# A sandwich block of self-attention, cross-attention, MLP and routed experts: a written-out opening in place of the general loop's first two turns

### What does this kernel compute?

```python
def attn_block(x):                                   # 16 heads of 8, weights shared by all sequences
    q, k, v = split(layer_norm(x, ln1_g, ln1_b) @ c_attn_w + c_attn_b)
    h = x + causal_softmax(q @ k.T / sqrt(8)) @ v @ attn_proj_w + attn_proj_b
    q = layer_norm(h, lnx_g, lnx_b) @ q_attn_w + q_attn_b
    k, v = split(enc @ x_kv_w + x_kv_b)              # one encoder sequence for all 32
    h = h + softmax(q @ k.T / sqrt(8) + tril2_mask + scorer) @ v @ x_proj_w + x_proj_b
    return h + gelu(layer_norm(h, ln2_g, ln2_b) @ fc_w + fc_b) @ mlp_proj_w + mlp_proj_b

def moe(x):                                          # one shared and eight routed experts, top 2
    return shared_swiglu(x) + sum(gate_e * swiglu_e(x) for e in top2(softmax(x @ gate_w + gate_b)))

x = x + layernorm(attn_block(layernorm(x)))
x = x + layernorm(moe(layernorm(x)))
```

### Which lines change?

The first turns of the loop (-2 and -1) are gone; their work is written out per engine, ahead of a loop that starts at turn 0. The loads are in four groups with semaphores of their own (first, next, the rest, late), and each engine waits for a group where it uses it. The statistics of pair 0 come ahead of the weights. The key operands of pairs 0 and 1 are copied by ScalarE's DMA queue while the query operands go by the SyncE queue; the values' projection goes to bank 1. The parts of the encoder's keys are copied, and the second operand slots' constants and most masks made, after the queries and keys of pairs 0 and 1. TensorE waits for the encoder's key copies and all weights only ahead of turn 1. In turn 0 the maxima scores of pair 1 are in the first attention phase, beside pair 0's transposed scores, and the second phase is left out.

```diff
...
-        def load_setup(eng, half):
-
-            jobs = [(w[:], s) for w, s in wide]
...
-            for o, i in jobs[half::2]:
-                eng.dma_start(o, i).then_inc(loaded.sem, 16)
-            return len(jobs)
...
+        first_sp = [(wqkv[:], c_attn_w), column(G1, ln1_g), column(B1, ln1_b)]
+        first_act = half_columns(BQ, c_attn_b[0:D]) + half_columns(BK, c_attn_b[D:2 * D])
+        next_sp = [(enc_tm[:], enc[0].rearrange("(k p) f -> p k f", p=128)), (wxkv[:], x_kv_w), (wxq0[:], q_attn_w),
+                   (key_bias[:], scorer), spread(bo, attn_proj_b, D), spread(bxo, x_proj_b, D)]
+        next_sp += output_rows(wo, attn_proj_w)
+        values_sp = output_columns(BV, c_attn_b[2 * D:3 * D])
+        next_act = half_columns(BXK, x_kv_b[0:D]) + half_columns(BXQ, q_attn_b)
+        next_act += [column(GX, lnx_g), column(BX, lnx_b), (b2[0:NE, :], rb2), (b2[NE:NE + 1, :], sb2)]
+        wide_sp = [(w1[:, 0:NE, :], rw1.rearrange("e p n -> p e n")), (w1[:, NE, :], sw1[0]),
+                   (w2[:, 0:NE, :], rw2.rearrange("e p n -> p e n")), (w2[:, NE, :], sw2[0]),
+                   (wfc[:], fc_w), (wmlp[:], mlp_proj_w.rearrange("(c p) n -> p c n", p=128))]
+        wide_sp += output_rows(wxo, x_proj_w)
+        narrow_sp = output_columns(BXV, x_kv_b[D:2 * D])
+        narrow_sp += [(wgate[:], gate_w), column(G2, ln2_g), column(B2, ln2_b), (bfc[:], fc_b.rearrange("(c p) -> p c", p=128)),
+                      spread(bmlp, mlp_proj_b, D), spread(bgate, gate_b, NE)]
+        late_sp = [(b1[:, 0:NE, :], rb1.rearrange("e (a p) -> p e a", p=128)),
+                   (b1[:, NE, :], sb1.rearrange("o (a p) -> p (o a)", p=128))]
+        FIRST = 16 * (len(first_sp) + len(first_act))
+        NEXT = 16 * (len(next_sp) + len(values_sp) + len(next_act))
+        ALL = 16 * (len(wide_sp) + len(narrow_sp))
+        LATE = 16 * len(late_sp)
...
             load_x(0)
-            LOADS.append(load_setup(sp, 0))
+            load(sp, first_sp, loaded_first)
+            load(sp, next_sp, loaded_next)
+            load_x(1)
+            load(sp, values_sp, loaded_next)
+            operand(sa, q_rows, q_parts, QPARTS, sa.qhi, sa.qmid, sa.qlo, sa.q_dma, 0, 0)
+            load(sp, wide_sp, loaded)
+            operand(sa, q_rows, q_parts, QPARTS, sa.qhi, sa.qmid, sa.qlo, sa.q_dma, 1, 1)
+            load_x(2)
+            max_rows(sa, 0, 0)
             sp.wait_ge(padded.sem, PADS)
             sp.wait_ge(made.sem, XK_PARTS)
...
+            load(sp, narrow_sp, loaded)
+            sp.wait_ge(filled.sem, XQ_FILLED)
+            program(body, 0, 1)
+            load(sp, late_sp, loaded_late)
+            program(body, 1, PAIRS + 3)
...
-            program(body)
+            identities()
+            rstd_x(0)
+            query_masks()
+            pool.wait_ge(shaped.sem, SHAPED[0])
+            for hh in range(2):
+                own = slice(HALF * hh + 32, HALF * hh + 64)
+                fill(k_op[own, 1].bitcast(F32), pair_of_bf16(0xBF80BF80))
+                pool.wait_ge(filled.sem, FILLED[0])
+            assert FILLED[0] == K1_FILLED
+            rstd_x(1)
+            pool.wait_ge(loaded_next.sem, NEXT)
+            add_bias(yb_tm, y_tm, bo, y_ready.done(0), sa.h.before(0), yb_ready)
+            low_part(qr, q_parts, sa.qr, sa.qmid, sa.qlo, sa.q_dma, 1)
+            low_part(kr, k_parts, sa.kr, sa.kmid, sa.klo, sa.k_dma, 1)
+            pool.wait_ge(*sa.klo.done(1))
+            for hh in range(2):
+                own = slice(HALF * hh + 32, HALF * hh + 64)
+                fill(xq_op[own].bitcast(F32), pair_of_bf16(0x3F803F80))
+                pool.wait_ge(filled.sem, FILLED[0])
+            assert FILLED[0] == XQ_FILLED
+            other_masks()
+            program(body, 0, 2)
+            pool.wait_ge(loaded.sem, ALL)
+            program(body, 2, PAIRS + 3)
...
+            def keys_out(j, par):
+                for made_part, n in ((sa.khi, 0), (sa.kmid, 1), (sa.klo, 2)):
+                    act.wait_ge(*made_part.done(j))
+                    for hh in range(2):
+                        rows = k_rows(sa, par, hh, SLOTS)
+                        for slot in range(6):
+                            if KPARTS[slot] == n:
+                                act.dma_start(rows[slot * HD:(slot + 1) * HD, :, :],
+                                              k_parts[HALF * hh:HALF * hh + HALF, n, :]).then_inc(sa.k_dma.sem, 16)
+            def projected(j):
+                copy_out(ps[:, 2, :], xT[:], sa.xT_ps.done(j), sa.v_ps.before(j), sa.xT_sb,
+                         cols[:, B1:B1 + 1], cols[:, G1:G1 + 1])
+                high_part(3, qf, q_parts, cols[:, BQS:BQS + 1], SCALE, sa.q_ps, sa.qr, sa.q_dma, sa.qf, sa.qhi, j)
+                high_part(2, kf, k_parts, cols[:, BK:BK + 1], 1.0, sa.k_ps, sa.kr, sa.k_dma, sa.kf, sa.khi, j)
+            norm_y(0)
+            norm_x(0)
+            act.wait_ge(loaded_first.sem, FIRST)
+            act.wait_ge(made.sem, MADE_QK)
+            projected(0)
+            act.wait_ge(enc_ps.sem, 1)
+            act.activation(encT[:], ps[:, 0, 0:T], ACT.Identity).then_inc(enc_sb.sem, 1)
+            act.wait_ge(padded.sem, K_PADS)
+            keys_out(0, 0)
+            act.wait_ge(made.sem, MADE_V0)
+            values(0, 0, 1)
+            act.wait_ge(enc_ps.sem, 2)
+            act.wait_ge(loaded_next.sem, NEXT)
+            act.activation(kxf[:], ps[:, 4, 0:T], ACT.Identity, bias=cols[:, BXK:BXK + 1]).then_inc(enc_sb.sem, 1)
+            act.activation(kx_parts[:, 0, :], ps[:, 4, 0:T], ACT.Identity, bias=cols[:, BXK:BXK + 1]).then_inc(enc_sb.sem, 1)
+            norm_x(1)
+            norm_y(1)
+            projected(1)
+            act.wait_ge(made.sem, XK_PARTS - 3)
+            values(1, 1, 1)
+            act.wait_ge(filled.sem, K1_FILLED)
+            keys_out(1, 1)
+            copy_out(ps[0:3 * H, 6, :].bitcast(BF16)[:, 0:NT], maxT[:], sa.mT_ps.done(0), ca.m_dma.before(0), sa.mT_sb)
             act.wait_ge(made.sem, SETUP_MADE)
-            program(body)
+            program(body, 0, 1)
+            act.wait_ge(loaded.sem, ALL)
+            program(body, 1, 2)
+            act.wait_ge(loaded_late.sem, LATE)
+            program(body, 2, PAIRS + 3)
...
                     maxima(ca, i - 1, 0, 2 * H)
                     maxima_parts(ca, i - 1)
+                if i == 0:
+                    maxima(sa, 1, 0, 2 * H)
+                    maxima_parts(sa, 1)
...
-                if exists(i + 1):
+                if exists(i + 1) and i > 0:
                     maxima(sa, i + 1, 0, 6)
...
+            key_pad(0)
+            stats_x(0)
+            key_pad(1)
+            stats_y(0)
+            first_weights()
+            query_parts(0)
+            low_part(qr, q_parts, sa.qmid, sa.qlo)
+            key_parts(0)
+            low_part(kr, k_parts, sa.kmid, sa.klo)
+            stats_x(1)
+            next_weights()
+            stats_y(1)
+            maxima(sa, 0, 0, 12)
+            query_parts(1)
+            key_parts(1)
+            encoder_parts()
+            maxima(sa, 0, 12, 2 * H)
+            maxima_parts(sa, 0)
+            program(body, 0, 1)
+            dve.wait_ge(loaded.sem, ALL)
+            program(body, 1, 2)
+            dve.wait_ge(loaded_late.sem, LATE)
+            program(body, 2, PAIRS + 3)
...
-            pe.wait_ge(shaped.sem, SHAPED[0])
-            pe.wait_ge(loaded.sem, 16 * LOADS[0])
...
-            pe.wait_ge(made.sem, SETUP_MADE)
-            pe.wait_ge(xk_dma.sem, 16 * 27)
...
-                attention_phase(sa, i, par, ca, i - 1, 1 - par, free_sum, free_gate)
+                if i == 0:
+                    attention_phase(sa, 0, 0, sa, 1, 1, free_sum, free_gate)
+                else:
+                    attention_phase(sa, i, par, ca, i - 1, 1 - par, free_sum, free_gate)
...
-                attention_phase(ca, i - 1, 1 - par, sa, i + 1, 1 - par, free_self_output, free_mlp)
+                if i > 0:
+                    attention_phase(ca, i - 1, 1 - par, sa, i + 1, 1 - par, free_self_output, free_mlp)
...
+            def query_scores(first, last):
+                for n in range(first, last):
+                    score_step(sa, -1, 0, n, sa, 0, 0, n, free_now, free_now)
+            def projections(j):
+                pe.wait_ge(*sa.x_ready.done(j))
+                if j:
+                    pe.wait_ge(*sa.qhi.done(j - 1))
+                    pe.wait_ge(*sa.khi.done(j - 1))
+                    pe.wait_ge(*sa.v_sb.done(j - 1))
+                transposes(ps[:, 2, :], x1_tm, sa.xT_ps)
+                pe.wait_ge(*sa.xT_sb.done(j))
+                by_feature(3, wq[:], xT, sa.q_ps)
+                by_feature(2, wk[:], xT, sa.k_ps)
+                by_token(1, xT, wqkv[:, 2 * D:3 * D], sa.v_ps)
+            pe.wait_ge(shaped.sem, 1)
+            pe.wait_ge(loaded_first.sem, FIRST)
+            pe.wait_ge(made.sem, MADE_QK)
+            projections(0)
+            pe.wait_ge(loaded_next.sem, NEXT)
```

(183 more changed lines are left out.)

94 lines of the change are left out of this document (10 added, 84 removed).

### What does the profiler show before the change?

The page is one execution under the profiler, slowest core; times in us unless marked ns, Lnnn a source line. Parts: engine busy times, 40 slices in busy tenths (PEclk is TensorE's granted clock), DMA queues, the critical chain, the costliest instruction groups (busy, mean ns, idle before and its releaser), DMA issues. The chain is left out here.

```text
span 1735.8 us, 39012 instructions
## 1 busy us (share of the span) xinstructions
PE 1440.2 (83%) x15448; PEld 888.5 (51%) x15448; DVE 1122.1 (65%) x3238; ACT 981.4 (57%) x1585; POOL 314.1 (18%) x426
## 2 busy tenths in 40 slices
PE   0186988899889898898889898988988898989867
PEld 0154656464655555464655555464655555555433
DVE  5146766676776767676766767776767767646334
ACT  0142566575665757574765757474756756471632
POOL 4102112121111212121211212121211112010110
PEclk9766889999999999999999999999999999998988
DMA  3121230402122130403122130303022121000000
GB/s 83 49 40 29 41 69 3 69 9 48 24 42 36 25 51 10 68 9 53 19 41 36 30 47 15 62 9 62 16 40 32 35 36 22 13 20 13 14 7 7
DMA packets 79214, 58.05 MB, mean 33 GB/s; under 512 B 11004, under 2 KB 78902, under 8 KB 79030
## 3 DMA queue, kind: packets, MB, share of 16 engines
q1 hardware_dynamic: 76084, 54.43, 17.9%
q10 hardware_dynamic: 2946, 1.12, 0.3%
HBM read 11.57 MB, written 4.19 MB: 9 GB/s over the span
## 5 line engine op out<-in xcount | busy, mean ns | idle before, releaser
L855 DVE TENSOR_REDUCE chunkmax<-ps 128x3 f32<-128x384 f32 (+1 forms) x1024 | 507.0, 553 | 110.0 <-PE ps L1139 104.8
L635 ACT ACTIVATE probs<-ps 128x768 f32<-128x768 f32 (+1 forms) x512 | 403.9, 809 | 134.9 <-PE ps L1134 130.8
L1202 PE MATMUL ps<-zT,w 128*128 128x512 f32 x576 | 277.6, 600 | 2.5 <-ACT silu_a L652 2.5
L652 ACT ACTIVATE silu_a<-ps,b 128x512 f32<-128x512 f32 x144 | 98.8, 686 | 200.5 <-PE ps L1202 200.3
L1119 PE MATMUL ps<-k_op,q_op 48*128 48x256 bf16 x512 | 149.6, 294 | 62.6 <-DVE chunkmax L855 45.4
L976 DVE SCALAR_TENSOR_TENSOR h_open<-ps,b,silu_a 128x512 f32<-128x512 f32 x128 | 95.9, 749 | 121.0 <-PE ps L1202 117.7
L1101 PE MATMUL ps<-q_op,k_op 51*128 51x256 bf16 x512 | 138.2, 279 | 39.5 <-ACT probs L635 18.3
L1202 PEld LDWEIGHTS ps<-zT,w 128*128 128x128 f32 x576 | 105.0, 191 | 111.0 <-issue 97.3
L1228 PE MATMUL ps<-hT,w 128*128 128x512 f32 x288 | 149.0, 598 | 12.4 <-DVE hT L982 12.4
L1131 PE MATMUL ps<-mask_q_lo,ident_lo 64*128 64x256 bf16 x512 | 149.0, 293 | 0.0
L1119 PE MATMUL ps<-xk_op,xq_op 51*128 51x256 bf16 x512 | 144.8, 284 | 5.0 <-DVE chunkmax L855 4.4
(11 more groups left out here) (232 smaller groups left out, 3425.4 us busy)
## 6 DMA issues: line engine op xcount, KB each, us to landing
q_op<-q_parts SPq DMA_DIRECT2D x192, 64.0 KB
k_op<-k_parts SPq DMA_DIRECT2D x192, 64.0 KB
xq_op<-xq_parts SPq DMA_DIRECT2D x192, 64.0 KB
x_tm<-in_L_attn_hidden_states SPq DMA_DIRECT2D x16, 256.0 KB, 6.0
x_keep<-in_L_attn_hidden_states SPq DMA_DIRECT2D x16, 256.0 KB, 6.1
out<-o_tm SPq DMA_DIRECT2D x16, 256.0 KB, 2.3
w<-in_L_ffn_rw SPq DMA_DIRECT2D x1, 1024.0 KB
q_op<-maxT SPq DMA_DIRECT2D x32, 24.0 KB
```

Of the source, the lines that this page charges most:

```text
L635: act.activation(probs[:, four % 2, 2 * pair:2 * pair + 2, 0:T + a.seen], ps[:, 2 * (g % 2):2 * (g % 2) + 2, 0:T + a.seen], ACT.Exp).then_ ...
L652: act.activation(silu_a[:], ps[:, 0, :], ACT.Silu, bias=b1[:, e, 0:1]).then_inc(silu.sem, 1)
L855: dve.tensor_reduce(chunkmax[:, b, at, :], ps[:, MAX_BANK[n], 0:3 * a.seen].rearrange("p (c n) -> p c n", c=3), AX.X, ALU.max).then_inc(a. ...
L1202: pe.matmul(ps[:, bank, :], w, src[:], start=True, stop=True).then_inc(sig.sem, 1)
```

### How long did it take before?

| | before |
|---|---|
| time, median of 3 runs | 1736.7 us (1735.65 to 1737.61) |
| time of the profiled execution | 1737.61 us |
| span in its trace | 1735.8 us |
| TensorE (PE) busy | 1440.2 us, 83% |
| VectorE (DVE) busy | 1122.1 us, 65% |
| ScalarE (ACT) busy | 981.4 us, 57% |
| GpSimd (POOL) busy | 314.1 us, 18% |
| mean granted TensorE clock | 0.952 of full |

### What happened to the run time?

New time over old: 0.975, so faster.

| | before | after |
|---|---|---|
| time, median | 1736.86 us (4 runs, 1735.65 to 1737.61) | 1692.98 us (4 runs, 1692.33 to 1696.43) |
| ratio to before, 95% interval | | 0.975 [0.9737, 0.9763] |
| time of the profiled execution | 1737.61 us | 1692.39 us |
| span in its trace | 1735.8 us | 1690.6 us |
| mean granted TensorE clock | 0.952 | 0.954 |

The account below looks back on a forecast made before the run. Latency was taken to bound the opening: about 42 us sooner at pair 0's attention phase plus 10 us net from the merged phase, together 52 us, turn 1 near 121 instead of 173 us; predicted 1685 us, between 1670 and 1703 us.

Parts of the forecast that it names:

- the change is worth what it takes off the start of turn 1: Opening: from turn 1 on the loop is the same and TensorE nearly always busy, so only an earlier turn 1 counts.
- 52 us at turn 1: Start of turn 1: about 42 us from pair 0's chain plus 10 us net from merging, near 121 instead of 173 us.
- operands complete at 33 us on two queues: Pair 0's opening chain: after projection at about 14 us, query and key operand copies complete at 33 us.
- The attention phase at 79.7 instead of 70 us: Pair 0's attention phase: predicted to begin near 70 us, about 42 us sooner than 112.6.
- GpSimd's late masks: Ahead of pair 0's attention phase, near 70 us: the masks may be the last work to end.
- Putting pair 1's maxima into pair 0's phase: Turn 0: merged phase adds about 4 us, saves most of an 18 us phase; counted as 10 us net.
- The way to be slower: SyncE's queue: deferred loads and copies ahead of turn 0's cross queries delay turn 1 past 173 us, ending near 1742 us; slower 0.03.
- 21.7 us of waiting before pair 0's projection: Kernel before: TensorE's projection of pair 0, at 58.0 us, was held 21.7 us by the last encoder-side copy.

### Why was the prediction right, and which term was off?

**The main cause was named and is shown.** The prediction was that the change is worth what it takes off the start of turn 1, after which the loop is the same. The time fell by 43.9 us (1736.86 to 1692.98 us), and turn 1 begins at 131.6 instead of 173.0 us, or 41.5 us sooner: 33.0 us because pair 0's chain stopped waiting for work that it doesn't need (its attention phase began at 79.7 instead of 112.6 us), and 8.5 us because pair 1's maxima have no phase of their own any more. The runs split this. The stages are TensorE's starts in us; the times are medians, beside 1737.8 us of the kernel before, except that the changed kernel's was taken beside 1736.9 us.

| kernel | pair 0's projection | first scores | turn 1 | time |
|---|---|---|---|---|
| before | 58.0 | 82.3 | 173.0 | 1737.8 |
| before, with the encoder's copies after pair 0's operands | 45.7 | 71.8 | 163.1 | 1726.0 |
| changed, but waiting for all loads | 31.8 | 57.0 | 145.4 | 1706.5 |
| changed | 13.4 | 43.7 | 131.6 | 1693.0 |
| changed, with pair 1's maxima again in a phase of their own | 13.4 | 44.8 | 140.6 | 1701.9 |

So 11.8 us of the time are the 27 copies of the encoder's keys and of bias rows (12.3 us at the projection), 13.5 us the load groups, and 8.9 us the merged phase (the last row against the one above it). The remaining 10 us of the 43.9 (43.9 - 11.8 - 13.5 - 8.9 = 9.7, good to some 3 us, and only if the parts add) lie in what separates the second row from the third besides the merge, which is above all pair 0's statistics ahead of the weights and the encoder's preparation behind its projection. That rest was not run alone, so that its cause is argued and not shown.

**The forecast of 1685 us counted 52 us at turn 1; it was 41.5 us.** The step that failed is the term "operands complete at 33 us on two queues". Pair 0's projection came at 13.4 us, as estimated (14), but its keys were usable at 43.7 us. From the projection on the prediction had counted 19 us, against 24.3 us in the kernel before; it took 30.3 us. Of the 10.7 us by which the keys were late, 3.9 us were the big expert and MLP loads, queued right behind the queries: with them held until the keys had landed, the first scores started at 39.9 us. The other 6.9 us were a wrong picture of the queues: I took the second queue to shorten the 24 operand copies. With the keys put behind the queries on one queue and the loads held, the first scores started at 39.9 us as well, though the last copy was issued 5.8 us later. From the first issue to the scores the 24 copies took 18.8 us on one queue in the kernel before (63.5 to 82.3), and with the loads held 20.9 us on two queues and 20.9 us on one. One queue alone issues 64 KB per 0.66 us, or 99 GB/s, and with the loads held the copies were served at 72 to 95 GB/s on two queues up to 36 us (121 GB/s in the last 2 us) and at 77 to 92 GB/s on one, so there was next to nothing left for a second queue to bring.

The rows point to where the limit lies: with the big loads held the mean DMA share stands at 0.57 while only these copies run, and in the changed kernel it doubles to 1.11 to 1.16 when the big loads join. That fits copies that use only half of the 16 engines. The Trainium skill, "DMA: Bandwidth & Descriptors", in "Why a DMA increments its semaphore by 16 and not by 1", says that a copy issued by these queues runs on the largest number of engines, up to 16, that divides the slowest dimension of both sides, and always the lowest-numbered ones. A slot's destination has 8 rows and its source 64, so by that rule it is the same 8 engines for every copy; the trace agrees, as far as a share of 0.57 against 1.14 can show it. The semaphores' updates in the trace of the changed kernel show the number more directly: the 192 copies of the queries make 1728 updates, 9 each, of which one comes by itself about 1 us after the issue and eight together with the data, while the 16 loads of x, over 128 rows, make 256, 16 each. The Trainium skill, on the same page, in "Issuing engines are not separate DMA queues", says that issuing from several engines saves only issuing time; the run on one queue agrees, 39.92 against 39.87 us. That a copy over 16 engines would be faster here was not tried, and one thing stays open: in the kernel before the same copies moved 89 to 102 GB/s at a share of 0.35 to 0.41, kept pace with their issue and landed 2.7 us after the last one.

**The attention phase at 79.7 instead of 70 us follows from that alone.** The prediction had the phase in which pair 0's attention is computed begin near 70 us. From the first scores to it I had counted 37 us (33 to 70), and it took 35.9 us.

**GpSimd's late masks, which the prediction said may end last ahead of that phase, did so, but they cost little.** TensorE idled 5.25 us until the last mask (made by 79.56 us). The two copies of pair 0's maxima, which the phase needs as well, were issued from 75.1 to 76.7 us, so that without the masks it could hardly have begun over 3 us sooner. The idle time was the same 5.2 us in the four experiments on the changed kernel, whose chains were shifted by up to 13 us; in the program the masks stand behind pair 1's key parts on GpSimd, so they move with that chain. Earlier masks were not tried.

**Putting pair 1's maxima into pair 0's phase was estimated at 10 us; undoing it alone cost 8.9 us.** The merged phase took 21.8 us against 17.5 us for pair 0's alone in the kernel before, as the prediction had it (about 4 us more); in return, from the output projection to the cross queries' transposes it was 7.1 us (106.05 to 113.11) instead of 19.7 us (134.75 to 154.46). What the prediction did not count is TensorE's time: without the merge TensorE was busy for 75.0 us up to turn 1, with it for 63.3 us, where the granted clock was 0.50 (1.2 GHz) for pair 1's scores alone and 0.89 in the merged phase. How much of the 8.9 us that is, no run separates.

**The way to be slower did not come about.** It was that the copies and loads put ahead of turn 0's own on SyncE's one queue would delay turn 1 past 173 us. They were issued by 105.2 us, about as forecast (104), and the first copy that turn 1 waits for was wanted at 115.8 us. The prediction also put 21.7 us of waiting before pair 0's projection down to such copies in the kernel before. Pair 0's normalised input was ready only at 45.0 us and the projection began at 58.0, so at most 13.0 us could be theirs; putting them later, alone, brought 12.3 us there.

**Part of the miss was made up by a term that I didn't have.** The lead of 41.5 us at turn 1 grew to 45.0 us by turn 2, where the granted clock was 0.92 and 1.00 of 2.4 GHz in stretches that had 0.87 and 0.90 before. Why it was granted otherwise is open. The forecast came 3.5 us nearer to the measured time by this, and that was luck.

### What carries over to other kernels?

In an opening, follow the first tile's own chain and ask of each wait in front of it whether that tile needs it: here that was worth 33 of the 41.5 us. Before giving copies a second DMA queue, look at whether their issue is what the reader waits for: here the DMA share stood flat at 0.57 and lasted 5 to 10 us past the last issue, and the second queue brought nothing. A load that is moved out of the way has to go somewhere: queued right behind the first operands it took 3.9 us back from them.

### What did the runs show of the hardware that was not expected?

- The 64 KB operand copies (8 destination rows each), once they had backed up, stood at a mean DMA share of 0.55 to 0.59 and for most of the time moved 72 to 95 GB/s, from one queue or from two. Towards their end on two queues they moved 121 GB/s (with the loads held) and 125 GB/s (with all loads at the start) at the same share. With the encoder's copies put behind them in the kernel before, they did so on one queue as well (0.57 and 91 GB/s from 58 to 60 us), though the kernel before itself had 0.38 and 100 GB/s. Why they back up in one case and not in the other is not settled.
- One issue on SyncE's queue took 10.56 us (a 64 KB expert load, at 32.39 us), when the loads were queued behind operand copies that had not landed; with the loads held until those had landed, the same issue took 1.52 us, and the six big loads 4.1 us together (39.75 to 43.80 us).
- In a profile, a wait that is put down to the last releaser can hide another one right behind it: the 5.25 us on the masks had the maxima's copies, issued up to 76.7 us, inside them.
